# Layer-1 P times V in eight tiles of the array, and the rows of the MLP stages turned by VectorE blocks and DMAs

**Profiler page.** The page is one execution under the profiler, slowest core; times in us unless marked ns, Lnnn a source line. Parts: engine busy times, 40 slices in busy tenths (PEclk is TensorE's granted clock), DMA queues, the critical chain, the costliest instruction groups (busy, mean ns, idle before and its releaser), DMA issues.

```text
span 251.7 us, 9862 instructions
## 1 busy us (share of the span) xinstructions
PE 239.5 (95%) x3727; PEld 181.3 (72%) x3727; DVE 162.6 (65%) x507; ACT 158.7 (63%) x396; POOL 154.1 (61%) x173
## 2 busy tenths in 40 slices
PE   5899889999999997999999999899999999999995
PEld 5776677787787774866777769576775766677775
DVE  7898888989989995454554543578888354442102
ACT  5469867767867749655444666887855666443340
POOL 4586847585685688577566677788774544554020
PEclk9999999999999999999999999999999999999999
DMA  6943433434355322411200000000000011110112
GB/s 189 327 139 84 126 133 108 128 102 130 105 176 169 105 64 86 131 55 67 83 0 0 0 0 0 4 4 0 3 4 0 3 42 42 42 32 11 44 42 83
DMA packets 17163, 18.01 MB, mean 72 GB/s; under 512 B 1648, under 2 KB 12656, under 8 KB 17136
## 3 DMA queue, kind: packets, MB, share of 16 engines
q1 hardware_dynamic: 16272, 15.41, 19.9%
q10 hardware_dynamic: 864, 2.24, 2.8%
HBM read 11.48 MB, written 4.59 MB: 64 GB/s over the span
## 4 chain that ended last, share of the span: by engine, by line
PE 80%; DVE 4%; POOL 4%; issue 3%; ACT 3%; DMA 2%; SPq 2%; POOLq 0%; ACTq 0%; DVEq 0%
PE bank L1278 23%; PE bank L1066 10%; PE pair L1066 10%; PE bank L1034 5%; PE bank L1144 4%; PE pair L1114 4%; PE bank L1126 3%; PE bank L1165 3%; PE pair L1291 3%; PE pair L1081 2%; PE bank L1073 2%; PE bank L1285 2%; PE bank L1316 2%; PE bank L1114 2%; PE bank L1094 2%
## 5 line engine op out<-in xcount | busy, mean ns | idle before, releaser
L818 ACT ACTIVATE xhat<-X,shift,rstd 128x128 f32 (+1 forms) x88 | 36.9, 485 | 40.9 <-POOL shift L340 40.9
L1278 PE MATMUL bank<-W,Kx 128*128 128x128 f32 x512 | 59.6, 275 | 0.0
L1278 PEld LDWEIGHTS bank<-W,Kx 128*128 128x128 f32 x512 | 58.5, 192 | 1.0 <-issue 1.0
L351 POOL TENSOR_TENSOR h<-hA,B 128x512 f32<-128x512 f32 x31 | 32.5, 1048 | 32.5 <-DVE hA L555 32.3
L555 DVE TENSOR_TENSOR hA<-bank,A 128x512 f32<-128x512 f32 x31 | 21.1, 681 | 32.8 <-PE bank L1034 17.6
L1066 PE MATMUL bank<-h,W 128*128 128x512 f32 x60 | 31.0, 597 | 1.4 <-ACT Kx L896 1.4
L338 POOL TENSOR_TENSOR rstd<-v_sb,minus_half 128x4 f32<-128x4 f32 x24 | 24.5, 1021 | 10.8 <-DVE v_sb L540 5.7
L1066 PE MATMUL pair<-h,W 128*128 128x512 f32 x62 | 29.4, 592 | 0.0
L359 POOL TENSOR_TENSOR Ss<-Sc,smax 128x512 f32<-128x512 f32 x16 | 16.8, 1050 | 18.0 <-DVE smax L581 17.9
L896 ACT ACTIVATE Kx<-bank,col 128x512 f32<-128x512 f32 x32 | 21.7, 677 | 8.1 <-PE bank L1066 8.1
L1034 PEld LDWEIGHTS bank<-ident,xhat 128*128 128x128 f32 x124 | 15.0, 142 | 14.8 <-issue 12.9
(11 more groups left out here) (157 smaller groups left out, 471.6 us busy)
## 6 DMA issues: line engine op xcount, KB each, us to landing
values_scratch<-Vs SPq DMA_DIRECT2D x8, 288.0 KB, 2.2
Vx<-values_scratch SPq DMA_DIRECT2D x32, 72.0 KB
gate<-gates_scratch SPq DMA_DIRECT2D x8, 256.0 KB
gate<-gates_scratch SPq DMA_DIRECT2D x4, 512.0 KB
out<-X SPq DMA_DIRECT2D x7, 256.0 KB, 2.3
Kx<-Ks SPq DMA_DIRECT2D x24, 64.0 KB, 2.3
X<-x SPq DMA_DIRECT2D x4, 256.0 KB, 5.9
W<-weights ACTq DMA_DIRECT2D x1, 640.5 KB, 3.7
```

What stands on the lines that cost most here:

```text
L351: pool.tensor_tensor(by_seq(h[:, p, :]), by_seq(hA[:, p, :]), B[:, seqs(gg)].unsqueeze(2).broadcast_to([P, GB, L]), ALU.add).then_inc(h_re ...
L818: last = act.activation(xhat[:, p, P * t:P * (t + 1)], X[:, x_tile(gg, t), :], ACT.Identity, bias=shift[:, p, t:t + 1], scale=rstd[:, p, t ...
L1278: last = pe.matmul(y[t // 2][:, P * t:P * (t + 1)], gT[:, p, n, P * t:P * (t + 1)], w(f"W2_{phase // 2}", n), start=(n == 0), stop=(n == N ...
```

**Timings so far.**

| | value |
|---|---|
| TensorE busy | 239.5 us (95%) |
| VectorE busy | 162.6 us (65%) |
| ScalarE busy | 158.7 us (63%) |
| GpSimd busy | 154.1 us (61%) |
| granted TensorE clock | 9 tenths or more in all 40 slices |
| `down`, L1278, in the chain that ended last | 23% |
| VectorE 32x32 block turn of 128x512, L598 | 16 times, mean 700 ns |
| DMA `Kx<-Ks`, 64 KB, issue to landing | 2.3 us |
| phase 1, layer-0 MLP, about | 97 to 153 us |
| phase 2, layer-1 attention, about | 153 to 188 us |
| phase 3, layer-1 MLP, about | 188 us to the end |

**Computes.**

```python
# layer 0 (16 heads of 8), conditioned by six projections of silu(cond)
h = layernorm(x, g1, be1) * (1 + scale_msa) + shift_msa
q, k, v = split(h @ Wqkv + bqkv)
x = x + gate_msa * (softmax(q @ k.T * 8 ** -0.5) @ v @ Wproj + bproj)
h = layernorm(x, g2, be2) * (1 + scale_mlp) + shift_mlp
x = x + gate_mlp * (gelu(h @ W1 + b1) @ W2 + b2)
# layer 1 (one head of 128)
h = film(rmsnorm(x, norm1_w), cond, film1_w, film1_b)   # x * (1 + scale) + shift
Q, K, V = h @ q_w + q_b, h @ k_w + k_b, h @ v_w + v_b
x = x + softmax(Q @ K.T * 128 ** -0.5) @ V @ proj_w + proj_b
h = film(rmsnorm(x, norm2_w), cond, film2_w, film2_b)
x = x + gelu(h @ mlp_w1 + mlp_b1) @ mlp_w2 + mlp_b2
```

**Change tried.** Three things are changed. In layer-1 attention, tiles 1 and 3 of a group have the sequences of their scores, their P and their V on partitions moved round by 64, so that a group's P times V uses eight 32x32 tiles of the array and writes two PSUM banks (`y1_banks`); for that V is made in sixteen matmuls of 32 tokens where it was four of 128. One PSUM bank holds `exp1_ps` where two did. In the MLP phases, the rows of the groups numbered 11 to 17 and 27 to 31 are no longer turned on TensorE: VectorE turns 32x32 blocks of them, one DMA stores them to DRAM and four load them back with the blocks in their places. `xhat` of those groups is written in another order for it. `modulate_turned` follows one step later than `modulate` did, reads SBUF where that read PSUM, and its `add_shift` moves with it. The first MLP step of phase 3 has values1 of the last group after up as before, with one more wait in `up`.

```diff
@@ -66,6 +66,8 @@
 
         gates_d = nc.dram_tensor("gates_scratch", [TB, 2, NT, D], F32, kind="Internal").ap()
         values_d = nc.dram_tensor("values_scratch", [2, P, TG * OW], F32, kind="Internal").ap()
+
+        turned_d = nc.dram_tensor("turned_scratch", [2, TB, L, TB, P], F32, kind="Internal").ap()
 
         X = sb("X", [P, NT, D])
         gate = sb("gate", [P, 2, NT, D])
@@ -102,19 +104,28 @@
         max1, top1, bias1, den1, rden1 = (sb(n, [P, TG]) for n in ("max1", "top1", "bias1", "den1", "rden1"))
         ssq, squares = sb("ssq", [P, 2, TG]), sb("squares", [P, TG, D])
         eps1 = sb("eps1", [P, 1])
+        xT, hTs = sb("xT", [P, 2, GN]), sb("hTs", [P, 2, GN])
         wqk = sb("wqk", [D, D + 2])
         gT = Kx
 
-        bank = [ctx.enter_context(nc.psum_tensor(f"bank{i}", [P, 512], F32)) for i in range(3)]
+        y_trio = ctx.enter_context(nc.psum_tensor("y_trio", [P, 1536], F32))
         pair = ctx.enter_context(nc.psum_tensor("pair", [P, 1024], F32))
-        bank += [pair[:, 0:512], pair[:, 512:1024]]
-        bank += [ctx.enter_context(nc.psum_tensor(f"bank{i}", [P, 512], F32)) for i in range(5, 8)]
+        bank = [ctx.enter_context(nc.psum_tensor(f"bank{i}", [P, 512], F32)) for i in (0, 2, 6)]
+        bank = [bank[0], y_trio[:, 512:1024], bank[1], pair[:, 0:512], pair[:, 512:1024], y_trio[:, 1024:], bank[2], y_trio[:, 0:512]]
         hT_ps, y_ps = bank[0], bank[1]
 
-        def exp1_ps(p):
-            return bank[5 + p][:, 0:P]
+        exp1_ps = bank[6][:, 0:P]
 
         v1_ps = pair[:, :].rearrange("p (t w) -> p t w", t=TG)
+
+        def y1_banks(g):
+
+            low = 0 if isinstance(g, int) and g == NG - 1 else 1
+            return y_trio[:, :].rearrange("p (o w) -> p o w", o=3)[:, low:low + 2, 0:2 * P]
+
+        def group1(t, b):
+
+            return L * ((b + 2 * (t % 2)) % TB)
 
 
         x_in = [sem(f"x_in{i}") for i in range(5)]
@@ -132,6 +143,7 @@
         fold_ready, rows_ready = sem("fold_ready"), sem("rows_ready")
         wqk_ready, wqk_copied = sem("wqk_ready"), sem("wqk_copied")
 
+        t_stored, t_loaded = sem("t_stored"), sem("t_loaded")
         stats_done, mv_done, v_ready, rstd_ready = sem("stats_done"), sem("mv_done"), sem("v_ready"), sem("rstd_ready")
         pool_chain, dve_chain = sem("pool_chain"), sem("dve_chain")
         xhat_ready, hT_ready, hA_ready, h_ready = (
@@ -180,6 +192,10 @@
         def by_seq(ap):
             return ap.rearrange("p (b t) -> p b t", t=L)
 
+        def exchanged(gg, phase):
+
+            return gg - 11 if phase == 1 else gg - 20
+
         def over_keys(ap):
             return ap.unsqueeze(2).broadcast_to([P, TG, L])
 
@@ -192,9 +208,10 @@
 
             for g in range(first):
                 step(g, g % 2)
-            with eng.Fori(0, turns) as i:
-                step(i * 2 + first, first % 2)
-                step(i * 2 + first + 1, (first + 1) % 2)
+            if turns:
+                with eng.Fori(0, turns) as i:
+                    step(i * 2 + first, first % 2)
+                    step(i * 2 + first + 1, (first + 1) % 2)
             for g in range(first + 2 * turns, NG):
                 step(g, g % 2)
 
@@ -310,10 +327,29 @@
                     at, up0 = W_AT["Wqkv"][0], W_AT["W1_0"][0]
                     sp.dma_start(W[:, at:at + 2 * D], weights[:, up0:up0 + 2 * D]).then_inc(wup_in, 16)
             sp.wait_ge(pv_done, 2 * NG - 1)
-            for n in range(NG // 2):
+            for n in range(2):
                 spread_gates(1, n, NG // 2)
 
+            def exchange(gg, phase):
+
+                n, p = exchanged(gg, phase), gg % 2
+                sp.wait_ge(hT_ready, gg + 1)
+                wait(sp, t_loaded, 16 * TB * n)
+                sp.dma_start(turned_d[p].rearrange("i s j f -> (i s) (j f)"), xT[:, p, :]).then_inc(t_stored, 16)
+                sp.wait_ge(t_stored, 16 * (n + 1))
+                if n > 1:
+                    sp.wait_ge(hA_ready, gg - 1)
+                for j in range(TB):
+                    sp.dma_start(hTs[L * j:L * (j + 1), p, :].rearrange("s (i f) -> s i f", i=TB),
+                                 turned_d[p, :, :, j, :].rearrange("i s f -> s i f")).then_inc(t_loaded, 16)
+
+            for n in range(7):
+                exchange(NG + 3 + n, 1)
+                if n < 2:
+                    spread_gates(1, n + 2, NG // 2)
             for g in range(NG - 1):
+                if g < 5:
+                    exchange(3 * NG + 3 + g, 3)
                 sp.wait_ge(x_updated, 3 * NG + 2 + g)
                 sp.dma_start(ov[:, x_group(g), :], X[:, x_group(g), :]).then_inc(out_done, 16)
             for half in range(2):
@@ -476,8 +512,10 @@
                         pool.wait_ge(gates_in[0], 16 * NG)
                         add_gated(0, 7)
                         return
-                    if phase == 1 or known(g, 0, 6):
+                    if first:
                         add_shift(gg + 2, p, phase, g)
+                    elif not (isinstance(g, int) and g == 1) and (phase == 1 or g < NG - 1):
+                        add_shift(gg + 1, 1 - p, phase, g - 1)
                     if phase == 1:
                         power(gg + 3, 1 - p)
                     elif known(g, 0, 5):
@@ -486,15 +524,17 @@
                         if p == 1:
                             pool.wait_ge(gates_in[1], 8 * (g + 1))
                         add_gated(1, g - 1)
+                        if isinstance(g, int) and g == NG - 1:
+                            add_shift(gg + 2, p, phase, g)
                     else:
                         keep(phase, g, p)
                 return step
 
             group_steps(pool, attention0)
-            group_steps(pool, mlp(1))
+            group_steps(pool, mlp(1), first=2, turns=2)
             power1(2 * NG + 3, 1)
             group_steps(pool, attention1, first=2, turns=2)
-            group_steps(pool, mlp(3), turns=2)
+            group_steps(pool, mlp(3), turns=0)
 
 
         @block.vector
@@ -555,6 +595,22 @@
                 dve.tensor_tensor(by_seq(hA[:, p, :]), by_seq(hT_ps[:, :]),
                                   A[:, seqs(gg)].unsqueeze(2).broadcast_to([P, GB, L]), ALU.mult).then_inc(hA_ready, 1)
 
+            def turn_rows(gg, p, phase):
+
+                n = exchanged(gg, phase)
+                dve.wait_ge(xhat_ready, gg + 1)
+                wait(dve, t_stored, 16 * n)
+                dve.transpose(xT[:, p, :], xhat[:, p, :]).then_inc(hT_ready, 1)
+
+            def modulate_turned(gg, p, phase):
+
+                dve.wait_ge(t_loaded, 16 * TB * (exchanged(gg, phase) + 1))
+                wait(dve, h_ready, gg - 1)
+                dve.tensor_tensor(hA[:, p, :].rearrange("p (t i r) -> p i t r", t=TG, i=TB),
+                                  hTs[:, p, :].rearrange("p (i t r) -> p i t r", i=TB, t=TG),
+                                  A[:, seqs(gg)].rearrange("p (t i) -> p i t", i=TB).unsqueeze(3)
+                                  .broadcast_to([P, TB, TG, L]), ALU.mult).then_inc(hA_ready, 1)
+
             def update(phase, g, p):
 
                 gg = phase * NG + g
@@ -564,7 +620,8 @@
                     dve.tensor_tensor(by_tile(yG[:, :]), by_tile(y_ps[:, :]), biases(phase), ALU.add).then_inc(y_used, 1)
                 elif phase == 2:
                     dve.wait_ge(x_updated, gg + 1)
-                    dve.tensor_tensor(X[:, x_group(g), :], by_tile(y_ps[:, :]), X[:, x_group(g), :],
+                    xg_of = X[:, x_group(g), :].rearrange("p (m o) d -> p m o d", o=2)
+                    dve.tensor_tensor(xg_of, y1_banks(g).rearrange("p o (m d) -> p m o d", m=2), xg_of,
                                       ALU.add).then_inc(x_updated, 1)
                 else:
                     dve.wait_ge(xg_ready, gg + 1 - NG)
@@ -659,7 +716,7 @@
                 dve.wait_ge(p1_ready, g + 1)
                 dve.reciprocal(rden1[:, :], den1[:, :]).then_inc(rden1_ready, 1)
                 dve.wait_ge(rden1_ready, g + 1)
-                dve.tensor_tensor(by_seq(Pn1[:, p, :]), by_seq(exp1_ps(p)), over_keys(rden1[:, :]),
+                dve.tensor_tensor(by_seq(Pn1[:, p, :]), by_seq(exp1_ps), over_keys(rden1[:, :]),
                                   ALU.mult).then_inc(p1_scaled, 1)
                 dve.wait_ge(p1_scaled, g + 1)
                 if known(g, 2, NG):
@@ -750,21 +807,22 @@
                         dve.tensor_copy(wqk[:, :], bank[6][:, 0:D + 2])
                         dve.tensor_scalar(wvp[:, D:D + 1], bank[6][:, D:D + 1], SCALE1, None, ALU.mult).then_inc(wqk_copied, 1)
                         return
-                    if phase < 3 or known(g, 0, 5):
+                    if not first and (phase == 1 or g < 6):
+                        turn_rows(gg + 2, p, phase)
+                    if phase == 1 or g < 5:
                         row_stats(gg + 3)
+                        dve.wait_ge(stats_done, gg + 4 - skipped)
```

(61 more changed lines are left out.)

**Effect.** The kernel now needs 1.7% more time.

The changed kernel takes 259.54 us (median of 4 runs, 257.53 to 263.98) against 254.25 us before (254.03 to 255.05): it is slower, by a ratio of 1.0174 with a 95% interval of 1.0138 to 1.0211. One run of the four, of 263.98 us, was slow as a whole and is left out of the ratio; the other three have a median of 258.40 us. The profiled execution spans 255.7 us, 4.0 us more than before.

A forecast was written before the change was run, and what follows sets the result against it. The prediction took TensorE, busy 95% of the span, to bound the kernel. Gains of 3 us from both MLP phases, 1 us at phase 3's start and 2 us in layer-1 attention summed to 6 us: 248.3 us, range 244.5 to 252.5 us.

The forecast's parts named there:

- TensorE bounded the steps before: In the phases touched: TensorE, busy 95% of the span, sets the steady steps, so what it sheds counts.
- the turning cost it 0.44 us in each MLP step: MLP phases: turning a group costs TensorE 0.44 us of a 7.45 us step; twelve groups lose it, at most 5.3 us.
- 0.25 us a step: MLP phases: the gain counted for each step, 3 us from both phases.
- The 1 us counted for the start of that phase: Start of phase 3, the layer-1 MLP: 1 us gained because it no longer waits to turn its second group.
- the trip through DRAM is hidden: MLP phases: the exchange through DRAM takes two DMAs of about 2.3 us, has a whole step, and should be hidden.
- The loop of block turn, statistics, modulation, power and scaling: MLP phases: this loop takes about 7.2 us against the 7.0 us that TensorE would need.
- P times V at 0.55 us: Layer-1 attention: P times V falls from 1.00 us to 0.55 us a group, at most 3.6 us over eight groups.
- V near 1.1 us: Layer-1 attention: V in pieces of 32 tokens has four times the passes, which overlap, so it stays near 1.1 us.
- the step would fall with them from 3.98 us to 3.65 us: Layer-1 attention: with VectorE nearly full, steps fall from 3.98 to about 3.65 us in six or seven steps: 2 us.
- The way to the other side that was named: MLP phases: modulation and GpSimd's gated additions collide; loop 7.9 us, twelve steps lose 0.45 us each, 259 us; slower given 0.10.

**Why the prediction was wrong.**

The forecast was 248.3 us, faster; measured were 259.54 us, slower. The main cause is that in the layer-0 MLP the store of turned rows meets the load of the MLP's gates. Three stores took 5.8, 7.5 and 7.2 us where one alone takes 2.0 us; VectorE, and behind it GpSimd and TensorE, waited for them, and the phase took 65.8 us in place of 58.5 us. With each gate load split into four DMAs whose outermost dimension is 32 instead of 4, and nothing else changed, the kernel took 248.84 us. With the rows of the layer-0 MLP turned on TensorE again and the rest of the change kept, it took 251.34 us.

Point by point:

- That TensorE bounded the steps before, and that the turning cost it 0.44 us in each MLP step, held. The whole of it arrived only in the layer-1 MLP: the steps fell from 7.45 to 7.01 us, where 0.25 us a step was counted, and the phase from 60.6 to 57.5 us. The 1 us counted for the start of that phase was about right: from its first `up` to its first `down` it took 8.3 us in place of 9.6 us.
- That the trip through DRAM is hidden, because two DMAs of 2.3 us have a whole step: this is the step that failed. The 2.3 us was the median of DMAs (`Kx<-Ks`, layer-0 attention) issued 4.1 to 5.0 us behind a gate load of half the size, and not beside a load of 512 KB. Those loads were in the kernel before, 8.5 us each from SyncE's queue in just these steps, off the critical path because no one needed them soon. The change put a transfer that is needed within a step beside them. The prediction took the latency of a DMA and not what else would be in flight.
- A guess made after the result, that the gate loads would be harmless in another queue, fell too: with three of the four issued by ScalarE, the stores beside them still took 5.8 to 7.8 us, and the kernel took 255.01 us. Without any gate load (another gate multiplied in) it took 248.88 us, no less than with the loads spread.
- The loop of block turn, statistics, modulation, power and scaling was put at 7.2 us. It is 7.57 us in the layer-0 MLP with the gate loads spread, so that phase gained 1.4 us where 1.75 us was counted (7 steps of 0.25 us). In the layer-1 MLP of the changed kernel the same chain of dependencies closes in 6.9 us (block turns at 216.98 and 223.90 us) and TensorE sets the step. The layer-1 steps are written out for VectorE and GpSimd, while steps 2 to 5 of the layer-0 MLP are a software loop. The last two steps of the layer-0 MLP are written out too, and their block turns are 6.84 us apart: modulation starts 1.50 us after the block turn, against 1.81 us in the software loop, and the power 2.18 us after modulation, against 2.50 us. So the difference goes with the loop and not with the phase. A kernel with all steps written out was not run.
- P times V at 0.55 us and V near 1.1 us were right in size: 0.59 and 1.02 us. That the step would fall with them from 3.98 us to 3.65 us, 2 us in all, was wrong, since a loop through queries, turning, modulation and shift takes about 3.9 us: the phase gained 0.6 us. The eight tiles alone, with the rows of the MLP phases turned on TensorE as before, gave 0.28% (253.97 against 254.63 us). With the turning moved ahead of the queries as well, steps fell to 3.4 us and the kernel to 250.90 us.
- The way to the other side that was named, that modulation from SBUF and GpSimd's gated additions hold each other up, did not happen: the modulation took 690 ns, as long as from PSUM. Its 259 us is near what was measured by chance (and its own sum, twelve steps of 0.45 us on 254.29 us, gives 259.7 us). VectorE is held up in another place, in the kernel before as well: `sqm`, an operation of 128x4 in the same loop, takes 0.82 to 0.93 us beside GpSimd's `h` and ends with it, and 0.22 us where no `h` runs.

With the gate loads spread, the kernel's 248.84 us lies close to the forecast of 248.3 us, but not because the sum was right: the layer-1 MLP gave 3.1 us where 2.25 us was counted, attention 0.6 us where 2 us was counted.

**What to carry to other kernels.**

Before a transfer is put on a path that someone waits for, list what else is in flight at that time and how long each takes: a bulk load that was off the critical path can hold up the transfers beside it, and here moving it to another queue did not free them. Where a DMA takes 8.5 us for 512 KB while the engines show two tenths busy, look at its outermost dimension: with 32 in place of 4 the same bytes held up nothing. And when TensorE is 95% busy, still follow each loop through the other engines once round: what is taken off TensorE counts only down to the longest of them. Here the order of two calls decided how much of the tiles' gain arrived, 0.7 us or 3.7 us. And a software loop is no free way to write steps: the same operations followed each other by 6.84 us written out and by 7.57 us in the loop.

**What was not expected of the hardware.**

- A gate load of 512 KB took about 8.5 us as one DMA with four rows outermost, at 94 GB/s while its data moved; split into four DMAs of 128 KB with 32 rows outermost, each landed in 2.7 us by the median.
- A store of 256 KB that takes 2.0 us alone took 5.8 to 7.8 us when it was issued 1.6 to 3.9 us behind such a load, in the same queue or in the other.
- P times V in eight 32x32 tiles takes 0.59 us where four take 1.00 us, though two of the eight share each row group of the array. V in 32 passes of 128x32 tiles takes 1.02 us, no longer than in 8 full passes.
- After one wait of TensorE of 3.5 us the granted clock fell to 0.54 for about 6.6 us, and an `up` took 6.5 us in place of 3.44 us. In the kernel with the gate loads spread, the clock is at 9 tenths or more in all slices of the page.
- The same steps of VectorE, GpSimd and ScalarE follow each other by 7.57 us in a software loop of VectorE and GpSimd and by 6.84 us where they are written out (the kernel with the gate loads spread).
- VectorE's `sqm`, 128x4, takes 0.22 us, and 0.82 to 0.93 us when GpSimd's `h` runs beside it.
